# Expert tiles of two widths, with the down weights split into halves in the first stage

## What was changed

There are now 10 tiles of 256 slots and then 7 of 128 (27 groups of 128 slots instead of 34). The routing gives each expert whole tiles of 256 and at most a few of 128, and moves parts between the kinds where one runs out. In the first stage 32 chunks of down weights are loaded, split by ScalarE and VectorE, and stored to DRAM as float16 halves; VectorE does its half of chunk c inside its sequence of one-hot blocks, eight chunks in round 0 (after blocks 0 to 7) and three in each of rounds 1 to 8. In the experts' stage one DMA of 2 MB brings both halves of an expert's down weights, ahead of the 8 gate/up chunks, into one of two buffers. The ring has 5 buffers, four PSUM banks take the pairs instead of three, the down projection comes after step 2, and the splits of the next tile's chunks 0, 1, ... come at fixed steps of the tile (`SPLIT_IN`). Loads begin when the tiles' experts are known.

```diff
-SLOTS = 256
-MOE_TILES = (TOP_K * NODES - TOP_K) // SLOTS + EXPERTS
+UNITS = (TOP_K * NODES - TOP_K) // P + EXPERTS
+NARROW = EXPERTS - 1
+WIDE = (UNITS - NARROW) // 2
+NARROW_AT = list(range(WIDE, MOE_TILES))
+SPLIT_AT = [(0, k) for k in range(8)] + [(r, k) for r in range(1, 9) for k in (5, 6, 7)]
...
 # prepare, SyncE
-            for k in range(MOE_TILES):
-                sp.dma_start(rows_in[k * SLOTS:(k + 1) * SLOTS, :]..., zero_rows[:]).then_inc(slots_zeroed, 16)
+            for u in range(UNITS):
+                sp.dma_start(rows_in[u * P:(u + 1) * P, :], zero_rows[:]).then_inc(slots_zeroed, 16)
+            split_load(0)
+            split_load(1)
+            for c in range(len(SPLIT_AT)):
+                split_store(c)
+                if c + 2 < len(SPLIT_AT):
+                    split_load(c + 2)
...
 # prepare, VectorE
+            def split_rest(c):
+                dve.wait_ge(down_hi, c + 1)
+                dve.scalar_tensor_tensor(split_down[:, c % 2, 1], raw_down[:, c % 2], W_SCALE, split_down[:, c % 2, 0],
+                                         ALU.mult, ALU.subtract).then_inc(down_lo, 1)
                     hots(r, k)
                     if r > 0 and k < SWEEP:
                         unpack(r - 1, k)
+                    if (r, k) in SPLIT_AT:
+                        split_rest(SPLIT_AT.index((r, k)))
...
 # experts, SyncE
-    RING = 6
-    AHEAD = 2
+    RING = 5
+    AHEAD = 3
+    SPLIT_IN = {2: {3: 0, 4: 1, 5: 2, 6: 3, 7: 4}, 1: {3: 0, 5: 1, 7: 2}}
+            def load_down(k, e):
+                if k >= 2:
+                    sp.wait_ge(S["down_mm"], GROUPS_TO[k - 1])
+                sp.dma_start(w_down[:, k % 2]..., down_table[bass.ds(e, 1)]...).then_inc(down_in[k % 2], 16)
-            load_weights(0, 0, 0, I_T)
+            sp.wait_ge(S["tiles_known"], 1)
+            for k in range(MOE_TILES):
+                if k:
+                    load_rows(k, e)
                 if k >= 2:
                     store_rows(k - 2)
-                load_weights(k, e, 0, CHUNKS_OF)
+                load_down(k, e)
+                load_gate_up(k, e)
+                if k == 0:
+                    sp.wait_ge(S["scattered"], 16 * 2 * TILES)
+                    load_rows(k, e)
...
 # experts, ScalarE (VectorE has the same order, with weights_lo)
                 sigmoid(m)
+                split = SPLIT_IN[WIDTH[k]] if k + 1 < MOE_TILES else {}
+                if i in split and i < I_T - 1:
+                    weights_hi(k + 1, split[i])
                 act_first(m)
                 if i == DOWN and k + 1 < MOE_TILES:
                     rows_first(k + 1)
+                if i in split and i == I_T - 1:
+                    weights_hi(k + 1, split[i])
                 if i == AHEAD - 1 and k:
-                    for n in range(DOWN, I_T):
+                    for n in range(len(SPLIT_IN[WIDTH[k - 1]]), I_T):
                         weights_hi(k, n)
-                    for j in range(SLOT_GROUPS):
+                    for j in range(WIDTH[k - 1]):
                         rows_done(k - 1, j)
```

More of the change, by code:

```diff
@@ L78 @@
 COPIES = 7
-SLOTS = 256
-SLOT_GROUPS = SLOTS // P
-MOE_TILES = (TOP_K * NODES - TOP_K) // SLOTS + EXPERTS
+UNITS = (TOP_K * NODES - TOP_K) // P + EXPERTS
+NARROW = EXPERTS - 1
+WIDE = (UNITS - NARROW) // 2
+assert 2 * WIDE + NARROW == UNITS
+MOE_TILES = WIDE + NARROW
+SLOTS = UNITS * P
+NARROW_AT = list(range(WIDE, MOE_TILES))
+WIDTH = [1 if k in NARROW_AT else 2 for k in range(MOE_TILES)]
+NUMBER = [NARROW_AT.index(k) if k in NARROW_AT else k - sum(n < k for n in NARROW_AT) for k in range(MOE_TILES)]
+FIRST_SLOT = [(2 * WIDE + NUMBER[k]) * P if WIDTH[k] == 1 else 2 * NUMBER[k] * P for k in range(MOE_TILES)]
+GROUPS_TO = [sum(WIDTH[:k]) for k in range(MOE_TILES + 1)]
+assert FIRST_SLOT[-1] == SLOTS - P
 FAR = 16384.0
+I_T = FF // P
+DOWN = I_T // 2
+SPLIT_AT = [(0, k) for k in range(8)] + [(r, k) for r in range(1, 9) for k in (5, 6, 7)]
+assert len(SPLIT_AT) == EXPERTS * DOWN
 NROWS = 96
@@ L166, in prepare @@
         gu_rows = sb("gu_rows", [P, P])
[L167 removed]
+        zero_rows = sb("zero_rows", [P, D])
+        raw_down = sb("raw_down", [P, 2, 2 * D])
+        split_down = sb("split_down", [P, 2, 2, 2 * D], F16)
         counts = log_count[:]
@@ L179, in prepare @@
         cols_out = sem("cols_out")
+        down_in = [sem(f"down_in_{n}") for n in range(2)]
+        down_out = [sem(f"down_out_{n}") for n in range(2)]
+        down_hi = sem("down_hi")
+        down_lo = sem("down_lo")
         const_ready = sem("const_ready")
@@ L244, in _ @@
                 sp.dma_start(expert_cols[e], cols[:, :, e, :]).then_inc(cols_out, 16)
-            sp.wait_ge(slots_zeroed, 16 * MOE_TILES)
+            sp.wait_ge(slots_zeroed, 16 * UNITS)
+            for n in range(2):
+                sp.wait_ge(down_out[n], 16 * len(SPLIT_AT) // 2)
             sp.wait_ge(cols_out, 16 * EXPERTS)
@@ L473, in copy_out, with split_first @@
                                        ).then_inc(copied, 1)
+            def split_first(c):
+                act.wait_ge(down_in[c % 2], 16 * (c // 2 + 1))
+                if c >= 2:
+                    act.wait_ge(down_out[c % 2], 16 * (c // 2))
+                act.activation(split_down[:, c % 2, 0], raw_down[:, c % 2], ACT.Copy, scale=W_SCALE
+                               ).then_inc(down_hi, 1)
             def logarithms(start, stop):
@@ L490, in _ @@
                     logarithms(0, EARLY)
+                for c, (at, _) in enumerate(SPLIT_AT):
+                    if at == r:
+                        split_first(c)
                 copy_out(r)
@@ L1253, in _, with experts @@
                         norm_turn(L + 1, 0, 2 * n - 1)
-def experts(nc, io, g, ident, rows_in, rows_out, expert_cols):
-    I_T = FF // P
+def experts(nc, io, g, ident, rows_in, rows_out, expert_cols, down_table):
     LNG = TILES // 2
     CHUNK = 2 * KT * P
-    DOWN = I_T // 2
-    CHUNKS_OF = I_T + DOWN
-    RING = 6
-    AHEAD = 2
+    RING = 5
+    AHEAD = 3
+    WIDEST = 2 * P
+    SPLIT_IN = {2: {3: 0, 4: 1, 5: 2, 6: 3, 7: 4}, 1: {3: 0, 5: 1, 7: 2}}
     STEPS = MOE_TILES * I_T
@@ L1276, in experts @@
         w_gu = sb("w_gu", [P, I_T, 2, 2, KT, P], F16)
-        w_down = sb("w_down", [P, DOWN, 2, 2, D], F16)
-        rows = sb("rows", [P, 2, SLOT_GROUPS, D])
-        rowsT = sb("rowsT", [P, 2, 2, KT, SLOTS], F16)
+        w_down = sb("w_down", [P, 2, DOWN, 2, 2, D], F16)
+        rows = sb("rows", [P, 2, 2, D])
+        rowsT = sb("rowsT", [P, 2, 2, KT, WIDEST], F16)
         cols = sb("cols", [P, 2, 3, 2 * I_T])
-        sig = sb("sig", [P, 2, SLOTS])
-        gated = sb("gated", [P, 2, SLOTS])
-        actT = sb("actT", [P, 2, 2, I_T, SLOTS], F16)
+        sig = sb("sig", [P, 2, WIDEST])
+        gated = sb("gated", [P, 2, WIDEST])
+        actT = sb("actT", [P, 2, 2, I_T, WIDEST], F16)
         o_rows = sb("o_rows", [P, 2, D])
@@ L1293, in experts @@
         weightT = sb("weightT", [EXPERTS, PAD])
-        greater = sb("greater", [P, TILES, EXPERTS, EXPERTS])
-        equal = sb("equal", [P, TILES, EXPERTS, EXPERTS])
+        n_pairs = TILES * EXPERTS * EXPERTS
+        greater, equal = (rows[:].rearrange("p b j d -> p (b j d)")[:, a * n_pairs:(a + 1) * n_pairs]
+                          .rearrange("p (t a b) -> p t a b", t=TILES, a=EXPERTS) for a in range(2))
         before = sb("before", [P, EXPERTS, EXPERTS])
@@ L1307, in experts @@
         padded = sb("padded", [P, EXPERTS], I32)
[L1308 to L1311, removed]
+        whole_units = sb("whole_units", [P, 2, EXPERTS], I32)
+        units = sb("units", [P, EXPERTS])
+        parts_of = sb("parts_of", [P, 2, EXPERTS])
+        caps = sb("caps", [P, 2])
+        over = sb("over", [P, 2])
+        moved = sb("moved", [P, 2, EXPERTS])
+        tiles_of = sb("tiles_of", [P, 2, EXPERTS])
+        tiles_before = sb("tiles_before", [P, 2, EXPERTS, EXPERTS])
+        base = sb("base", [P, 2, EXPERTS])
+        stop_tile = sb("stop_tile", [P, 2, EXPERTS])
+        wide_slots = sb("wide_slots", [P, EXPERTS])
+        offset = sb("offset", [P, 2, EXPERTS])
+        step = sb("step", [P, EXPERTS])
+        beyond = sb("beyond", [P, TILES, EXPERTS])
         slot = sb("slot", [P, TILES, EXPERTS])
@@ L1331, in experts @@
         x_in_sem = [ctx.enter_context(nc.semaphore(f"m_x_in_{n}")) for n in range(LNG)]
+        down_in = [ctx.enter_context(nc.semaphore(f"m_down_in_{n}")) for n in range(2)]
         raw_in = [ctx.enter_context(nc.semaphore(f"m_raw_in_{n}")) for n in range(RING)]
@@ L1335, in experts @@
         block = ctx.enter_context(nc.Block())
[L1337 to L1340, removed]
         @block.sync
@@ L1363, in load_rows, with load_gate_up @@
                              ).then_inc(rows_loaded[k % 2], 16)
-            def load_weights(k, e, first, stop):
+            def load_down(k, e):
+                if k >= 2:
+                    sp.wait_ge(S["down_mm"], GROUPS_TO[k - 1])
```

(142 more changed lines are left out.)

111 lines of the change are left out of this document (61 added, 50 removed).

## The program it belongs to

```
g      = x + gnn(layernorm(x), edges)              # four layers, softmax over edge counts
y      = layernorm(g)
w, sel = softmax(top_k(y @ router_w + router_b, 2))
for e in 8 experts:                                # gate_up_proj [e, 512, 2048], down_proj [e, 1024, 512]
    gate, up = split(y @ gate_up_proj[e] + b)
    out     += w_e * (((up + 1) * gate * sigmoid(1.702 * gate)) @ down_proj[e] + b_down)
result = g + out
```

## Baseline

| what | us |
|---|---|
| median of 3 runs | 2757.34 (2755.71 to 2757.38) |
| the profiled execution, own time | 2759.36 |
| its span | 2757.6 |
| TensorE busy in the span | 2500.3 (91%) |
| VectorE / ScalarE / GpSimd busy | 1886.7 / 1220.8 / 876.9 |
| TensorE busy in the 510 us from 2180 to 2690, experts | 504.6 |
| VectorE / ScalarE busy in the same stretch | 330.0 / 263.9 |
| TensorE busy in the 120 us from 2060 to 2180, routing | 57.4 |

### Its profile

How to read it: one execution, slowest core, us unless ns; L and a number is a source line. 1 busy time by engine, 2 the same in 40 slices (tenths; PEclk the granted TensorE clock), 3 DMA queues, 4 the chain that set the end, 5 groups by cost and what they waited for, 6 DMA issues and landing times. The chain is left out here.

```text
span 2757.6 us, 56709 instructions
## 1 busy us (share of the span) xinstructions
PE 2500.3 (91%) x22379; PEld 1715.8 (62%) x22379; DVE 1886.7 (68%) x3551; ACT 1220.8 (44%) x1612; POOL 876.9 (32%) x494
## 2 busy tenths in 40 slices
PE   4998999499999899999899998999994699999995
PEld 2554555267785477764677854777742477777773
DVE  7565778865558666678565586566787577777775
ACT  0101211266662266652566621666522365666662
POOL 6001000164454444554544544444631200000003
PEclk8998999699999999999999999999995799999998
DMA  5000000100000000000100000000103577777775
GB/s 199 1 0 3 1 0 0 31 13 12 19 17 27 20 13 11 19 32 12 32 12 19 17 28 20 13 11 19 32 1 97 188 227 232 233 230 227 223 227 169
DMA packets 223111, 185.29 MB, mean 67 GB/s; under 512 B 15533, under 2 KB 179799, under 8 KB 222933
## 3 DMA queue, kind: packets, MB, share of 16 engines
q1 hardware_dynamic: 219732, 172.62, 20.5%
q0 software_dynamic: 3200, 10.24, 1.2%
HBM read 157.12 MB, written 25.70 MB: 66 GB/s over the span
## 5 line engine op out<-in xcount | busy, mean ns | idle before, releaser
L705 POOL TENSOR_TENSOR gnn_work<-gnn_work 128x1250 f16<-128x1250 f32 x160 | 409.6, 2569 | 471.1 <-ACT gnn_work L1012 471.1
L530 PE MATMUL pre_bank<-dst_hot,src_hot 125*128 125x512 f16 x1600 | 441.4, 384 | 33.0 <-DVE dst_hot L352 28.6
L101 PE MATMUL moe_bank<-moe_rowsT,moe_w_gu 128*128 128x256 f16 x3264 | 365.6, 273 | 4.5 <-issue 3.1
L840 DVE CUSTOM_DVE_ANT_0 gnn_work<-gnn_psum,log_count 128x1250 f32<-128x1250 f32 x160 | 233.6, 1460 | 181.9 <-PE gnn_psum L101 173.1
L101 PEld LDWEIGHTS moe_bank<-moe_rowsT,moe_w_gu 128*128 128x128 f16 x3264 | 318.0, 98 | 50.2 <-issue 7.1
L532 PE MATMUL pre_bank<-dst_hot,src_hot 125*128 125x113 f16 x1600 | 344.5, 215 | 0.0
L530 PEld LDWEIGHTS pre_bank<-dst_hot,src_hot 125*128 125x128 f16 x1600 | 158.1, 99 | 233.6 <-DVE dst_hot L352 22.9
L101 PE MATMUL gnn_psum<-gnn_qk 128*128 128x512 f16 (+1 forms) x1440 | 280.1, 340 | 20.2 <-DVE gnn_best L840 16.1
L101 PE MATMUL gnn_psum<-gnn_v,gnn_pT 128*128 128x128 f16 x4800 | 292.2, 219 | 0.0
L1004 ACT ACTIVATE gnn_work<-gnn_work,gnn_shift 128x1250 f32<-128x1250 f32 x160 | 213.4, 1334 | 160.0 <-DVE gnn_shift L843 160.0
L101 PEld LDWEIGHTS gnn_psum<-gnn_v,gnn_pT 128*128 128x128 f16 x4800 | 274.4, 98 | 0.0
(11 more groups left out here) (230 smaller groups left out, 3996.4 us busy)
## 6 DMA issues: line engine op xcount, KB each, us to landing
moe_raw<-in_L_ffn_gate_up_proj SPq DMA_DIRECT2D x272, 256.0 KB, 3.4
moe_raw<-in_L_ffn_down_proj SPq DMA_DIRECT2D x68, 512.0 KB, 4.4
slot_rows_in<-zero_rows SPq DMA_DIRECT2D x17, 512.0 KB, 14.9
moe_rows<-slot_rows_in SPq DMA_DIRECT2D x17, 512.0 KB, 5.3
slot_rows_out<-moe_o_rows SPq DMA_DIRECT2D x34, 256.0 KB, 4.4
gnn_raw<-in_L_gnn_m_w SPq DMA_DIRECT2D x8, 1024.0 KB, 5.2
gnn_raw<-in_L_gnn_wq SPq DMA_DIRECT2D x16, 256.0 KB, 2.9
gnn_raw<-in_L_gnn_wk SPq DMA_DIRECT2D x16, 256.0 KB, 3.3
```

Of the source, the lines that this page charges most:

```text
L101: ins = pe.matmul(out, stationary(a, k), moving(b, k), start=k == 0 and i == 0, stop=k == n_k - 1 and i == len(PASSES) - 1)
L530: pe.matmul(bank[i][:], src_hot[:, slot, i * P:(i + 1) * P], dst_hot[:, slot, 0:512], start=start, stop=stop)
L705: pool.tensor_tensor(parts[:, t % NP, 1, 0:NODES], probs[:, t % NP, 0:NODES], parts[:, t % NP, 0, 0:NODES], ALU.subtract).then_inc(S["e_lo ...
L840: dve.tensor_tensor_reduce(probs[:, t % NP, 0:NODES], scores, log_count[:, t, :], 1.0, 2 * MASKED, ALU.add, ALU.max, slot).then_inc(S["bes ...
```

## Forecast, written ahead of the run

It took TensorE to bound the experts' stage before, with late loads taking back nearly all its gain. Experts' stage +8, first stage +18 and start +6 gave +32 us, about 2788; it predicted 2784 us, range 2728 to 2818.

## Measured

Slower: a run takes 2.0% more time than it did.

The kernel after took 2809.97 us (median of 4 runs, 2807.62 to 2813.92), the kernel before 2756.53 us (2753.84 to 2757.38, 4 runs): a ratio of 1.0197, with a 95% interval of 1.0179 to 1.0215. It is slower by 53 us.

A forecast was written before the change was run, and what follows sets the result against it.

The forecast's parts named there:

- the sum behind it: Whole kernel: 8 us in the experts' stage, 18 in the first stage and 6 before the first tile, +32 us.
- TensorE would save 105 us: Experts' stage: seven narrow tiles at 17 us instead of 32 save 105 us if TensorE stays the bound.
- VectorE and ScalarE were off the path: Experts' stage: the VectorE and ScalarE splits that leave the tiles lie off the path; no size given.
- The loads take it back: Experts' stage: loads take nearly all the gain; 2 MB of down weights go first, chunk 0 landing some 21 us after down projection began.
- ScalarE then stands ahead of the activations that free the PSUM banks: Experts' tiles: ScalarE waits in order for chunk 0 from about 13.5 us on, ahead of the activations freeing PSUM banks.
- Tiles of 36 and 30 us: Experts' stage: 36 us per wide tile, 30 per narrow, 570 less about 5, against about 557 before: +8 us.
- 18 us in the first stage: First stage: VectorE waits after block 0 for a down chunk queued behind the zeros, costing TensorE about 18 us.
- 6 us before the first tile: Before the experts' first tile: longer routing and loads that now begin with the scatter add some 6 us.
- The central value a little below the sum: Whole kernel: 2784 us predicted, a little below the sum's about 2788 us.
- the way to the other side: Experts' stage: loads keep up, wide tiles 33 us, narrow 24, 498 in all; kernel 2722 us. Chance of faster: 0.27.

## Looking back

### Why the prediction came out as it did

The direction was right and the time lies inside the range, but the central value, 2784 us, was too low: 53 us were lost and 27 forecast, and the sum behind it, 32 us, was short by 18 us in the traces (49.8 us). Most of that shortfall is one term, the growth of the experts' stage: 8 us forecast, 22.7 measured. Point by point:

- *TensorE would save 105 us, seven tiles at 17 us instead of 32, if it stayed the bound.* A narrow tile needs 17.1 us of TensorE, as forecast. But TensorE did not stay the bound, and none of the gain arrived. That VectorE and ScalarE were off the path before the change holds, though they were busier than the table of times before says: 399.0 and 322.3 us of the 510 from 2180 to 2690 us, not 330.0 and 263.9, while TensorE was busy 506.9.
- *The loads take it back: the 2 MB of down weights go ahead of the chunk for which ScalarE waits.* This is the main cause of the measured outcome, and the runs show it: with the down load issued after the gate/up loads, and nothing else changed, the kernel took 2729.3 us instead of 2810, faster than the kernel before by 0.96%. The instants were as forecast: loading began 11.7 us after the down projection, and chunk 0 was split at 21.4 us (21 forecast). ScalarE's place in line matters too: with the loads left as they are, and the next tile's splits begun two steps later and fewer of them done ahead, the kernel took 2750.9 us.
- *ScalarE then stands ahead of the activations that free the PSUM banks.* The bank was not what TensorE waited for last. In a wide tile VectorE had read the bank that TensorE needed next by 2443.5 us, half a microsecond after TensorE ran dry; the rest of the 3.2 us was the wait for the next tile's turned rows, done at 2446.2, which stand in the same line behind the late chunk. The forecast had the wait on ScalarE right and named another way for it to reach TensorE.
- *Tiles of 36 and 30 us, +8 us in all for the experts' stage.* This is the step that failed, by its size: the tiles took 37.4 and 31.5 us and the stage grew by 22.7 us. The 36 and 30 were estimates without a sum behind them, so which part of them was short can only be argued. For the wide tiles the trace shows a cost that the forecast does not name: after 3.2 us of idle time TensorE's granted clock fell (0.68 over 2448 to 2451 us), and three gate/up steps took 9.70 us, against 8.02 us for as many matmuls at the full clock. That is 1.7 us a tile, where the estimate was short by 1.4. With the down load moved, the wide tiles had no such idle time, TensorE's clock was 1.00 throughout, and a tile took 32.2 us. In the narrow tiles the clock fell as well (to 0.50, the lower of its two levels, from 2679 to 2682 us), but TensorE waited again right after, so that their 1.5 us can't be put down to it.
- *18 us in the first stage, from VectorE waiting for a down chunk queued behind the zeros.* 19.0 us measured. With the splits of the first round of one-hot blocks moved to later rounds, 16.6 us of it were gone, and the kernel took 2795.7 us. VectorE waited 42 us, but TensorE lost less than half of that: between 15 and 70 us it was busy 34.4 us before the change and 16.1 us after, because before the change the one-hot columns of that stretch were slow as well (below). The forecast does not say how it came from the wait to 18 us, so the closeness of that number is no proof of its working.
- *6 us before the first tile, from loads that run together with the scatter and a longer routing.* 6.2 us in the traces, but the cause was not tested. Two kernels with the first tile's chunks loaded ahead of its down weights started that tile 2.1 us earlier and at the same time as the kernel after, so the order of these loads is not shown to matter here.
- *The central value a little below the sum.* The terms add up to 2789 us, where the forecast says about 2788, and the shift to 2784 went the wrong way. The shift leaned towards the way to the other side, loads that keep up, with a chance of 0.27 for a faster kernel and 498 us for the experts' tiles. In the kernel as it stands the DMA engines were all but idle for a wide tile's down projection (a share of 0.00 from 2421 to 2424 us) and full afterwards, and the stage took 580.5 us. With the down load moved it took 500.2, so that way was real, but it belongs to another order of the loads; and narrow tiles took 26.3 us even then, not the 24 it assumed.

The Trainium skill says in "PSUM — Partial Sum Buffer", under "Engine vs sequencer instructions", that the queues of ScalarE, VectorE and GpSimd are strictly first in, first out. The trace agrees: in a wide tile the matmuls of gate/up step 4 were done at 2434.3 us, and their sigmoid on ScalarE ran at 2441.2, since it stood behind a split that waited 7.8 us for its chunk.

### What to carry to other kernels

When a tile gets shorter, look first at when its loads can start and what stands ahead of them in the queue: here 2 MB that were needed a tile later were loaded ahead of half a MB that an engine was standing for, and that order alone was worth 80.7 us. Work on prefetched data that is placed in an engine's program waits there with everything behind it, so it belongs behind the instant at which its data lands, in the shortest tile and in the first round too. Compare a stage's DMA share with when the DMA engines are busy: in the two tiles looked at, mean shares of 0.69 (wide) and 0.75 (narrow) hid stretches of 12 and 6 us with hardly any traffic, and then a full queue.

### What the runs showed of the hardware

One-hot columns of VectorE that take 0.38 us took 3.5 us while GpSimd ran its own arithmetic in the same stretch. The timeline of the kernel with the splits out of round 0 has one:

```profile
28.22 3.55 DVE L394 TENSOR_SCALAR src_hot<-columns,src_number 125x640 f16<-125x640 f16 x1
...
58.30 0.38 DVE L394 TENSOR_SCALAR src_hot<-columns,src_number 125x640 f16<-125x640 f16 x1
```

In the kernel before, one of these began at 27.93 us and ended at 31.48, and GpSimd's operation ran from 27.91 to 31.29. The Trainium skill, "SBUF — State Buffer", "Who interferes with whom", says that VectorE and GpSimd share a pair of ports that, when both need it, one instruction holds to its end while the other is blocked; these times agree with it. So TensorE was short of columns there before the change too, and undoing the 42 us of waiting gave back 16.6.

The DMA engines at a full share moved 410 GB/s (share 1.01) while the 2 MB of down weights, laid out contiguously for each partition, went by, and 290 GB/s (share 1.17) while the gate/up chunks did, whose rows are 512 bytes. Whether the length of the rows makes the difference was not tested. And a tile of 256 slots came down from 37.4 to 32.2 us with only the order of the loads changed, and to 33.1 with only the splits moved, without touching one matmul.
